# First layer's queries and keys projected with bare integer codes, features first, among the attention of the heads

## The diff under test

- Queries and keys are projected features-first: the codes minus 8 are the stationary operand (whole numbers, exact in one part), the normalised activations, high and low, the moving one. One unit is 128 features x 512 tokens; its four blocks of 128 inputs are four separate sums, two to a slot of `big`, in two passes each.
- The scale of a feature and input block is applied while the four sums are added: the first on ScalarE, three on VectorE. VectorE multiplies the two halves with the sine table (64 partitions each), GpSimd multiplies with the cosine and adds. No transposes follow; ScalarE and VectorE split the result out of SBUF.
- The units of the next group are dealt among the T steps of the heads of this one; each half of a unit takes the next of the two slots that the score rows use. The first group's first six units stand in the feed-forward part.
- Values are projected for two groups at once (256 columns, three passes), also dealt among the T steps.
- A quarter of the copies of transposed probabilities is VectorE's instead of a third; five buffers instead of six; the probability rows are packed.

```diff
 for g in range(KVH):
+    seam(("C", RF, 1), ("O", 4), ("C", RF, 0), ("O", 5), ("O", 6), ("O", 7), ("C", 0, 1), ("O", 0), ("S", 0, 4),
+         ("C", 1, 1), ("O", 1), ("S", 0, 5), ("O", 2), ("S", 0, 6), ("O", 3), ("S", 0, 7), ("C", 0, 0), ("C", 1, 0))
+    for h in range(RF):
+        items = units_after(g, h)
+        places = {(1, 5): 1, (0, 0): 1, (0, 1): 1, (0, 3): 1}
+        if h == 2:
+            places = {(1, 1): 1, (1, 5): 1, (0, 0): 1, (0, 1): 1, (0, 2): 1, (0, 3): 1}
+        if h == 3:
+            places = {(1, 3): 1, (1, 4): 1, (1, 5): 1, (1, 7): 1, (0, 0): 1, (0, 2): 1}
...
+        for c in (1, 0):
+            for j in range(CH * (c + 1)):
+                add(layer, "T", g, h, c, j)
...
+                if c == 1:
+                    rows = {0: [(h, 0), (h, 1)], 1: [(h, 2)], 2: [(h, 3)], 3: [(h + 1, 4)], 4: [(h + 1, 5)],
+                            6: [(h + 1, 6)], 7: [(h + 1, 7)]}.get(j, [])
...
+def units_after(g, h):
+    own = {0: [(g, 2, 1), (g, 2, 0)], 1: [(g, 3, 1), (g, 3, 0)]}
+    if g + 1 < KVH:
+        own.update({2: [(g + 1, RF, 1), (g + 1, RF, 0), (g + 1, 0, 1)],
+                    3: [(g + 1, 0, 0), (g + 1, 1, 1), (g + 1, 1, 0)]})
+    return [("P", *unit, part) for unit in own.get(h, []) for part in range(2)]
...
 # tensor
-three(ps[:, :QC], [(h, l, w_hi[:, k, :QC], w_lo[:, k, :QC]) for k, (h, l) in enumerate(xnT(t))])
-three(ps[:, QC:GC], [(h, l, w_hi[:, k, QC:], w_lo[:, k, QC:]) for k, (h, l) in enumerate(xnT(t))]
...
-for i in range(CH):
-    ins = T.transpose(qk_bank[m][:, i * P:(i + 1) * P],
-                      rot[:, b * CH + i, s * HD:(s + 1) * HD], ident[:])
...
+elif what == "P":
+    g, s, b, half = a
+    slot_free(pe, step)
...
+    for k in range(2 * half, 2 * half + 2):
+        bank = ps[:, k % 2 * HID:(k % 2 + 1) * HID]
+        T.matmul(bank, w[:, k], xnT_hi[:, k, cols], start=True, stop=False)
+        ins = T.matmul(bank, w[:, k], xnT_lo[:, k, cols], start=False, stop=True)
 # vector
-V.tensor_tensor(rot1[:].rearrange("p (h i) -> p h i", i=HALF),
-                ps[:, :RC].rearrange("p (h i) -> p h i", i=HALF), cs, ALU.mult)
-V.scalar_tensor_tensor(r2[:, :, 0], src[:, :, 1], -1.0, sn, ALU.mult, ALU.mult)
-V.tensor_tensor(r2[:, :, 1], src[:, :, 0], sn, ALU.mult).then_inc(S["rot_mul"], 1)
+V.scalar_tensor_tensor(part[:, u % 2], ps[:, k % 2 * HID:(k % 2 + 1) * HID], channel_scales(g, s, k),
+                       part[:, u % 2], ALU.mult, ALU.add).then_inc(S["part_added"], 1)
...
+V.tensor_tensor(crossed[:HALF], part[HALF:, u % 2], sin[HALF:, cols], ALU.mult)
+V.tensor_tensor(crossed[HALF:], part[:HALF, u % 2], sin[:HALF, cols], ALU.mult
+                ).then_inc(S["crossed_done"], 1)
 # scalar
+A.activation(part[:, u % 2], slot(step)[:, :HID], ACT.Copy, scale=channel_scales(g, s, 0)
+             ).then_inc(S["part_first"], 1)
 # gpsimd
-G.tensor_tensor(rot[:, t], rot1[:], rot2[:], ALU.add).then_inc(S["rot_added"], 1)
+G.tensor_tensor(rotated(s, b), part[:, u % 2], cos[:, cols], ALU.mult).then_inc(S["cos_done"], 1)
...
+G.tensor_tensor(rotated(s, b), rotated(s, b), crossed[:], ALU.add).then_inc(S["rot_done"], 1)
```

More of the change, by code:

```diff
@@ L36 @@
 NS = RF * NT
-NPT = 6
+NPT = 5
 STEPS = RF * (NT + CH)
@@ L244, in first_bank @@
             return big[w // 2][:, HID:]
-        mix, order = [], []
+        start, layer = [], []
+        s_index, t_index, item_index = {}, {}, {}
+        unit_index, turn_index = {}, {}
+        staged = []
         out_tiles = [*range(CH, NT), *range(CH)]
-        s_index, t_index = {}, {}
-        def schedule():
[L256 to L285, removed]
@@ L287, in build_program, with add @@
-        schedule()
-        def later_softmax(steps):
+        raw_place = {RF: 0, 0: 1, 1: 2}
+        columns = [RF, *range(RF)]
+        def add(into, *step):
+            what = step[0]
+            if what == "S" and step[1] == 0:
+                s_index[step[2:]] = len(s_index)
+            if what in ("S", "P", "V"):
+                item_index[step] = len(item_index)
+            if what == "P" and step[4] == 0:
+                unit_index[step[1:4]] = len(unit_index)
+            if what == "C":
+                turn_index[step[1:]] = len(turn_index)
+            if what == "T" and step[1] == 0:
+                t_index[step[2:]] = len(t_index)
+            if what == "W":
+                step = ("W", len(staged))
+                staged.append(latest[-1])
+            into.append(step)
@@ new lines, in schedule, with seam @@
+        def schedule():
+            for piece in (("c", 0, RF), ("v", 0, 0), ("v", 0, 1), ("c", 0, 0), ("c", 0, 1)):
+                add_piece(start, *piece)
+            for t in range(NT):
+                add(layer, "V", 0, t)
+            add(layer, "Z")
+            first_units = [(0, s, b) for s in (RF, 0, 1) for b in (1, 0)]
+            for t in range(NT):
+                add(layer, "F", t)
+                if t < 6:
+                    add(layer, "P", *first_units[t], 0)
+                    if t:
+                        add(layer, "R", *first_units[t - 1])
+                    add(layer, "P", *first_units[t], 1)
+                elif t == 6:
+                    add(layer, "R", *first_units[5])
+                    add_piece(layer, "c", 0, 2)
+            for g in range(KVH):
+                def seam(*things):
+                    for what, *a in things:
+                        if what != "O":
+                            add(layer, what, g, *a)
+                        elif g:
+                            add(layer, "O", g - 1, *a)
+                seam(("C", RF, 1), ("O", 4), ("C", RF, 0), ("O", 5), ("O", 6), ("O", 7), ("C", 0, 1), ("O", 0), ("S", 0, 4),
+                     ("C", 1, 1), ("O", 1), ("S", 0, 5), ("O", 2), ("S", 0, 6), ("O", 3), ("S", 0, 7), ("C", 0, 0), ("C", 1, 0))
+                waiting, later = [], []
+                for h in range(RF):
[5 more added lines that the diff above has]
+                        places = {(1, 3): 1, (1, 4): 1, (1, 5): 1, (1, 7): 1, (0, 0): 1, (0, 2): 1}
+                    values = {(1, 1): 1, (1, 2): 1, (1, 7): 1, (0, 2): 1} if g % 2 and g + 1 < KVH and h < 2 else {}
+                    pieces = {(1, 1): [("o", g, h)], (0, 2): []}
+                    if g % 2 == 0 and g + 2 < KVH and h < 2:
+                        pieces[1, 5] = [("v", g // 2 + 1, h)]
+                    if h == 0:
+                        pieces[0, 2].append(("c", g, 3))
+                    if g + 1 < KVH:
+                        if h == 1:
+                            pieces[0, 2].append(("c", g + 1, RF))
+                        if h == 2:
+                            pieces[1, 3] = [("c", g + 1, 0)]
+                            pieces[0, 2].append(("c", g + 1, 1))
+                        if h == 3:
+                            pieces[0, 2].append(("c", g + 1, 2))
+                    early_at = {(2, 0, 3): 0, (3, 1, 3): 1, (3, 1, 6): 2, (3, 0, 2): 3} if g == KVH - 1 else {}
+                    for c in (1, 0):
+                        for j in range(CH * (c + 1)):
+                            add(layer, "T", g, h, c, j)
+                            for n, (left, step) in enumerate(later):
+                                later[n] = (left - 1, step)
+                            while later and later[0][0] <= 0:
+                                _, step = later.pop(0)
+                                add(layer, *step)
+                                if step[0] == "R" and step[2] >= 2 and step[2] != RF:
+                                    later.append((2, ("C", *step[1:])))
+                                    later.sort(key=lambda e: e[0])
+                            waiting.append(("PV", g, h, c, j))
+                            if len(waiting) == 3:
+                                add(layer, *waiting.pop(0))
+                            if c == 1:
+                                rows = {0: [(h, 0), (h, 1)], 1: [(h, 2)], 2: [(h, 3)], 3: [(h + 1, 4)], 4: [(h + 1, 5)],
+                                        6: [(h + 1, 6)], 7: [(h + 1, 7)]}.get(j, [])
+                                for row in rows:
+                                    if row[0] < RF:
+                                        add(layer, "S", g, *row)
+                            for _ in range(places.get((c, j), 0)):
+                                if items:
+                                    item = items.pop(0)
+                                    add(layer, *item)
+                                    if item[4]:
+                                        later.append((1, ("R", *item[1:4])))
+                                        later.sort(key=lambda e: e[0])
+                            if (c, j) in values:
+                                add(layer, "V", (g + 1) // 2, CH * h + list(values).index((c, j)))
+                            for piece in pieces.get((c, j), []):
+                                add_piece(layer, *piece)
+                            if (h, c, j) in early_at:
```

(170 more changed lines are left out.)

593 lines of the change are left out of this document (267 added, 326 removed).

## The program it belongs to

```python
def _dequant(codes, scales):                      # GS = 128
    w = codes.astype(jnp.float32) - 8.0
    return w * jnp.repeat(scales, GS, axis=0)
q = hidden_states @ _dequant(q_codes, q_scales)   # 512 -> 32 heads x 128
k = hidden_states @ _dequant(k_codes, k_scales)   # 512 -> 8 heads x 128
v = hidden_states @ _dequant(v_codes, v_scales)   # 512 -> 8 heads x 128
q = _rope(q); k = _rope(k)     # pairs: xe*cos - xo*sin, xo*cos + xe*sin
scores = jnp.einsum('bhqd,bhkd->bhqk', q, k) * scale + mask
attn = jax.nn.softmax(scores, axis=-1)
out = jnp.einsum('bhqk,bhkd->bhqd', attn, v)
return out @ _dequant(o_codes, o_scales)
```

## Baseline

| | |
|---|---|
| median of three runs | 1937.61 us (1935.32 to 1938.44) |
| the profiled execution's own time | 1939.27 us |
| its span in the profile | 1937.3 us |
| TensorE busy | 1781.5 us (92%) |
| VectorE busy | 1051.8 us (54%) |
| ScalarE busy | 805.3 us (42%) |
| GpSimd busy | 574.2 us (30%) |
| chain that ended last, by engine | PE 81%, DVE 8%, ACT 6%, issue 3%, POOL 1%, DMA 1% |
| rotation by VectorE out of PSUM (L696), 640 columns, 64 times | 0.825 us each |
| addition of the rotation's halves by GpSimd (L1193), 64 times | 1.567 us each |
| PE waits for a transposed probability tile's copy (L1394 after DVE L759) | 31.4 us |

### Profiler output for the unedited kernel

One profiled execution on the slowest core, in us unless ns is written; L12 is line 12 of the kernel. 1 busy time (PEld: TensorE's weight loads), 2 busy tenths in 40 slices (PEclk: granted clock), 3 DMA queues, 4 the chain that ended last, 5 costly groups with the idle time before them and its releaser, 6 DMA issues.

```text
span 1937.3 us, 26814 instructions
## 1 busy us (share of the span) xinstructions
PE 1781.5 (92%) x10344; PEld 1227.9 (63%) x10344; DVE 1051.8 (54%) x1691; ACT 805.3 (42%) x1665; POOL 574.2 (30%) x465
## 2 busy tenths in 40 slices
PE   5788899899999899899899899989899999999998
PEld 4676686686686687677677677667666444434444
DVE  6245445445535535535535544555555887869831
ACT  2015415505504514513523522532000676758764
POOL 2335424424524533533533532533100100000300
PEclk9989999999999999999999999999999999989999
DMA  4101201201100200200110101021200222204001
GB/s 145 33 1 39 71 1 39 71 1 39 55 17 28 66 17 12 71 28 11 55 44 11 55 28 52 23 98 34 43 1 0 51 34 35 44 2 67 23 2 44
DMA packets 35563, 72.30 MB, mean 37 GB/s; under 512 B 6768, under 2 KB 10096, under 8 KB 35440
## 3 DMA queue, kind: packets, MB, share of 16 engines
q1 hardware_dynamic: 35440, 70.60, 13.1%
HBM read 55.63 MB, written 2.10 MB: 30 GB/s over the span
## 4 chain that ended last, share of the span: by engine, by line
PE 81%; DVE 8%; ACT 6%; issue 3%; POOL 1%; DMA 1%; ACTq 0%; SPq 0%; DVEq 0%
PE big L231 11%; PE big L233 10%; PE big L232 10%; PE cb L1407 9%; PE cb L1600 7%; PE tb L1584 7%; PE tb L1394 5%; PE cb L231 4%; PE cb L233 4%; PE cb L232 4%; PE big L1498 3%; ACT prob L1039 3%; DVE nmax L745 2%; DVE st_w L627 1%; PE big L1382 1%
## 5 line engine op out<-in xcount | busy, mean ns | idle before, releaser
L1203 POOL TENSOR_TENSOR prob<-prob,prec 128x640 f32<-128x640 f32 (+7 forms) x256 | 293.0, 1148 | 432.2 <-DVE prec L718 430.5
L900 DVE TENSOR_REDUCE mpart<-big 128x2 f32<-128x1024 f32 x256 | 311.1, 1225 | 79.9 <-PE big L1498 78.8
L1152 ACT ACTIVATE prob<-tb 128x512 f32<-128x512 f32 x512 | 278.9, 596 | 110.4 <-PE tb L1584 104.5
L1407 PE MATMUL cb<-pT,v 128*128 128x512 f32 (+3 forms) x768 | 308.7, 488 | 0.9
L1039 ACT ACTIVATE prob<-big,nmax 128x640 f32<-128x640 f32 (+7 forms) x256 | 188.6, 739 | 146.0 <-DVE nmax L745 145.1
L745 DVE TENSOR_REDUCE nmax<-big 128x1 f32<-128x640 f32 (+7 forms) x256 | 192.0, 753 | 62.5 <-PE big L1382 58.8
L1394 PE MATMUL tb<-ident,prob 128*128 128x128 f32 x1152 | 190.6, 276 | 31.4 <-DVE pT L759 31.4
L231 PE MATMUL big<-kT_hi,qT_hi 128*128 128x512 f32 (+3 forms) x384 | 187.3, 488 | 33.8 <-ACT prob L1039 32.3
L1584 PE MATMUL tb<-qst,kst 50*128 50x512 f32 x512 | 204.7, 477 | 0.9 <-ACT prob L1152 0.7
L1498 PE MATMUL big<-kst,qst 48*128 48x512 f32 x512 | 179.8, 459 | 3.9 <-DVE mpart L900 3.6
L231 PE MATMUL big<-w_hi,xnT_hi 128*128 128x512 f32 (+1 forms) x512 | 173.7, 339 | 10.3 <-POOL wo_lo L1177 9.5
(11 more groups left out here) (229 smaller groups left out, 3165.5 us busy)
## 6 DMA issues: line engine op xcount, KB each, us to landing
st_codes<-in_qkv_codes SPq DMA_DIRECT2D x32, 384.0 KB, 3.2
st_scales<-in_qkv_scales SPq DMA_DIRECT2D x32, 384.0 KB, 3.9
st_codes<-in_o_codes SPq DMA_DIRECT2D x32, 256.0 KB, 2.6
st_scales<-in_o_scales SPq DMA_DIRECT2D x32, 256.0 KB, 3.3
qst<-comp_hi SPq DMA_DIRECT2D x64, 64.0 KB, 2.4
kst<-comp_hi SPq DMA_DIRECT2D x64, 64.0 KB, 2.5
x<-in_x SPq DMA_DIRECT2D x4, 512.0 KB, 5.4
wqk_f<-in_wqk SPq DMA_DIRECT2D x4, 512.0 KB, 4.4
```

Source lines behind the costliest of these rows:

```text
L900: V.tensor_reduce(mpart[:, m % 2, 2 * p:2 * p + 2, i, kc:kc + 1], bank[:].rearrange("p (h n) -> p h n", h=2), AXX, ALU.max, negate=True).t ...
L1152: A.activation(prob[:, kb % NPK, h], tb[use % 2][:], ACT.Exp, scale=SCALE1).then_inc(S["exp1_done"], 1)
L1203: G.tensor_tensor(p, p, prec[:, k:k + 1].to_broadcast([P, n]), ALU.mult).then_inc(S["norm_done"], 1)
L1407: T.matmul(cb[u % 2][:, lo:], v0[:, j], pT[:, n % NPT, lo:], start=j == 0, stop=j == CH * (c + 1) - 1).then_inc(S["step_done"], 1)
```

## Forecast, written ahead of the run

TensorE was taken to bound the first layer's attention. Per group, 13.8 us saved less 4 for the seam and 3 for VectorE's queue gave 7, 55 over eight groups: 1882 us, range 1835 to 1932.

## Timing with the edit

Change in run time: +5.8%.

The kernel with the change takes 2049.23 us (median of four runs, 2047.33 to 2049.58) against 1936.46 us of the kernel before: a ratio of 1.0578, 95% interval 1.0563 to 1.0593. It is 113 us slower.

The account below looks back on a forecast made before the run.

Parts of the forecast that it names:

- TensorE's work, 110 us less: First layer's attention: fewer projection passes and no transposes of rotated tiles take 13.8 us a group off TensorE, 110 over eight.
- VectorE, "3 us a group": Attention of heads 1 to 3: VectorE's queue delays row maxima and the freeing of score slots, costing 3 us a group.
- strongest way to a slower kernel: VectorE, its products reading only SBUF beside GpSimd, limits heads 2 and 3: 139 us a group, 1955 us; slower 0.12.
- The seam, "4 us a group": Between groups, TensorE sees row 7's whole chain: about 5.5 us idle against a bit over 1, costing 4 us a group.
- One group "lasts about 137 us": First layer's attention before the change: a group of four heads lasts about 137 us, 126 of them TensorE busy.

## Afterwards

### Why the prediction was wrong

The forecast was 1882 us, faster; the kernel takes 2049, slower by 5.8%.

**The main cause.** The change gave VectorE the scaled sums of queries and keys and took their rotation from PSUM to SBUF: 22 us of sums and 24 us of products a group, where the rotation had cost it 14. This work stands in VectorE's queue among the row maxima that the softmax waits for, and the sums are what frees a PSUM slot that holds half a unit (a projection of 128 features x 512 tokens); units and score rows share two such slots. With sums and products cut to single columns, and GpSimd made to wait for the products, the kernel took 1920.15 us beside 1938.10 of the kernel before, 130 us less than the changed kernel's 2050 there. The second cause is the seam between groups, where TensorE pauses before it can transpose the first head's probabilities: mended as well, the kernel took 1858.65 us, 61.5 us less again. Each works twice, by the pause and by the clock that falls with it: the first takes 81 us off TensorE's idle time and 46 us off its busy time, the second 35 and 27 us. Both runs leave out a part of the computation, so they tell the causes and not a time that the full kernel can reach.

**How VectorE's work delays TensorE: in part open.** With only the products cut, which free no slot, the kernel took 1973.68 us, 79 us less, and the waits for slots fell from 147 to 110 us: VectorE's load delays TensorE even where the instructions that free the slots are as before. With the sums cut too, and GpSimd waiting, it took some 50 us less again, and the waits were 79 us. How much of this second part is the queue and how much the slot that a sum holds was not tried.

**TensorE's work, 110 us less: right in kind.** The count of passes gives it (the forecast's rounded terms add up to 13.4 us a group, 107 us, and not to its 13.8 and 110), and with both causes taken away the kernel stood 79 us under the one before it. A fall of 110 us shows nowhere in the changed kernel's busy time (1781.5 before, 1773.8 after): by this estimate the fall of 8 us that shows leaves 102 us of matmul time that the low clock added. The clock bears it out: the time at 1.2 GHz rose by 245 us, and half of that is 122 us, if TensorE never paused in it.

**The clock: a term that the sum left at nothing.** The sum counted each pause of TensorE at its length alone. In the changed kernel TensorE idles 6.1 us at each seam; the granted clock falls to 0.50, the lower of its two levels, before TensorE starts again and stays there for most of the 9 us that follow. Further falls come in the stretches with units, where it pauses 1 to 2.6 us again and again. In all, the time at 1.2 GHz (the span times twice what the mean clock lacks to 1) rose from 54 to 299 us. With 26 matmuls of no use put into each of seven seams, the wait being as long as ever, the kernel took 2025 us for 2053: the clock stayed at 1.00 at the seam, and the time at 1.2 GHz was 2 x 0.057 x 2021.6 = 230 us. The Trainium skill, "TensorE: Matmul & The Clock Gate", section "What's actually happening", has the array's clock throttled by default and released by activity; the trace agrees, by the 0.50 behind the 6.1 us pause and the 1.00 once the pause is filled.

**VectorE, "3 us a group": the step that failed.** For row maxima and slots that come late because of VectorE's queue, the forecast took 3 us a group. It had VectorE's busy time rise by 20 us a group, beside the attention, with sums and half-height products at 0.69 us each. The sums take 0.75 us, near enough. The products take 0.81 and 1.55 us, since GpSimd's product with the cosine starts at the same time: with GpSimd made to wait they took 0.73 and 0.69, and the kernel 34 us less (ratio 1.0401 for 1.0578). The Trainium skill, "SBUF — State Buffer", section "Who interferes with whom", says that a VectorE instruction with two SBUF inputs contends with a GpSimd instruction that reads SBUF, and that such contention is an exclusive lock. The trace agrees: a product of one column took 1.10 us beside GpSimd's, and 0.15 us after it was made to wait. The splits, which now read two SBUF inputs, took 0.90 to 1.05 us in place of 0.69, some 3 us a group that the forecast did not count. So VectorE's busy time rose by 30 us a group (146 to 207 us in two). This load is bunched in the heads that carry units, where VectorE is busy 2.9 of 3 us for stretches (from 390 to 399 us, for one), and waits for slots rose from 32 to 147 us in the layer, some 14 us a group in place of 3. The forecast named this mechanism, with the products that read only SBUF beside GpSimd, as its strongest way to a slower kernel; it gave slower 0.12 and priced it at 1955 us, 94 us under what came.

**The seam, "4 us a group": the wait right, its clock missing.** Nothing is left for TensorE between the last score row of the first head and the transposition of its probabilities, so it waits for maximum, exponential, reciprocal and scaling; the forecast put the pause at 5.5 us, 4 more than before, and it is 6.1. Mended, the seam gave 61.5 us, 7.7 a group: 4.4 of idle time, as forecast, and 3.3 of busy time, which is the clock. VectorE's queue has a hand in it as well. In the changed kernel the row's reciprocal stands behind two splits and comes 1.4 us after the exponential's end, but GpSimd is busy with the row before for half of that. With score rows 6 and 7 merely moved ahead of two projections the kernel gained 22 us, since the reciprocal then stood behind two additions and two splits and came 6.3 us after the maximum; it had to be moved too.

**One group "lasts about 137 us":** it lasts 150; 137 was a stretch of the trace and not a group. This did not carry the sum, but the forecast's price of the slower way, 139 us a group, stood on it. A group lasts 167 us after the change.

**What is left.** 1858.65 us is still 30 us above 1938.1 - 110 = 1828. TensorE's idle time in that kernel is 156.0 us, that of the kernel before 155.8, so the 30 us lie in its busy time: 1700.8 us where 1781.5 - 110 = 1671.5 was to be expected. The time at 1.2 GHz is 115 us there for 54 before, and half of the difference of 61 us is 30 us. So the clock can account for all of it. Waits for slots are 81 us for the 32 of before, in place of others that are gone. What lowers the clock there was not tried; no run gave the units slots of their own.

### What to carry to other kernels

When work is moved off the engine that bounds a kernel, ask where it stands in the other engine's queue and who waits behind it; a busy share of 54% said nothing of the stretches where VectorE had no room. Price a pause of TensorE by its length and by the matmuls behind it at half clock: here the two were of one size (116 us more idle, an estimated 102 us more busy). Before dealing work to VectorE and GpSimd side by side, look at whether both read SBUF at that moment, VectorE with two inputs; one wait more made this kernel 34 us faster.

### What the runs showed of the hardware

- With a pause of 6.1 us the granted clock fell to 0.50 before the pause had ended, and stayed there for most of the 9 us behind it; with the pause filled by matmuls it stayed at 1.00.
- In the stretches with units the clock fell too, without a pause as long as that. In the changed kernel TensorE was idle for 1.2, 2.0 and 2.0 us in turn ahead of this fall to 0.50:

```profile
396.00:399.00 3.00, 1.04 (x8) 0.89 (x9) 2.93 (x5) 0.00 (x0) 0.93 (x2) 1.00 0.36 105
399.00:402.00 3.00, 1.05 (x10) 0.89 (x9) 2.55 (x5) 1.40 (x5) 2.31 (x2) 0.71 0.27 78
402.00:405.00 3.00, 3.00 (x11) 2.18 (x11) 1.95 (x4) 1.08 (x4) 1.11 (x3) 0.50 0.00 0
```

- A VectorE product of 64 x 1 elements took 1.10 us on average while GpSimd multiplied two SBUF tiles, and 0.15 us when GpSimd waited for it; one of 64 x 512 took 1.55 us beside it and 0.69 us without. The collision cost the small one 0.95 us and the large one 0.86, so here its price did not depend on the size of the instruction that was held up. GpSimd's product was held up too: 1.63 to 1.72 us on average in the changed kernel, 1.28 to 1.29 where it waited for VectorE's.
